# Attention phase of a fused four-phase block: a new timetable for scores, projections, transposes and loads

## What was changed

The scores for the maxima run 22 steps ahead of the turned scores where they ran 32: the prologue has 22 steps, and the last ten steps of scores of batch 7 fall into body 7. Dense products are issued two a step (Q, output) or four a step (K and V) where they were issued three and six. The steps of the projections, K's transposes (now in the order of the token tiles), the maxima's turns and the output's turns are new. The maxima are turned in free columns of the second bank of the value products where they were turned in the Q bank, with waits between the two uses. SyncE loads the next context without first waiting for Wo's transposes, which move from before body 0 to its steps 20 to 25; it writes the context's split copies before it transposes them. GpSimd splits Wo after batch 2's x, and splits contexts and x at other steps.

```diff
@@ -409,11 +409,13 @@
     LAG = 3
     BST, BAV, BS, BM = 0, 2, 4, 6
 
-    PQ, PK = (15, 21), (19, 25)
-    TURN0, TURN1 = 27, 0
-    NEG0, NEG1 = 27, 4
-    OTURN, OUT = (5, 6), (7, 11)
+    LEAD = 22
+    Q0, KV0, Q1, KV1 = 19, 25, 28, 2
+    TURN = (30, 0, 6, 8)
+    NEG0, NEG1 = 26, 10
+    OTURN, OUT = (4, 10), (7, 13)
     NORM = LAG + 8
+    MAXB = BAV + 1, (HD0 + 1) * 32
     MOMENTS, DEV, MEAN, NORMED, MOMENTS2, DEV2, MEAN2, NORMED2, CLIP, HIGH, LOW, PLACE = range(12)
     AHEAD = ((0, 2), (1, 3), (4, 5), (6, 7), (8, 10), (9, 11), (13, 14), (15, 16), (17, 18), (19, 22), (20, 23), (21, 24))
 
@@ -423,8 +425,8 @@
 
     NPIECE = 32
     ROUND = 12582912.0
-    SUM_AT = [1, 5, 9, 13, 17, 21, 25, 29]
-    CUT_AT = [1, 6, 11, 17, 23, 28]
+    SUM_AT = [2, 7, 9, 13, 15, 17, 21, 30]
+    CUT_AT = [2, 7, 13, 15, 22, 30]
     LAST_AT = [1, 3, 5, 7, 9, 11, 13, 15, 17, 19, 21, 23, 25, 27]
 
     def front_at(b, n):
...
@@ -497,22 +503,20 @@
                     sp.wait_ge(ev["KV1"], f - 1)
                 for t in range(2):
                     sp.wait_ge(c_lo, 2 * f + t + 1)
+                    rows = slice((2 * f + t) * P, (2 * f + t + 1) * P)
+                    sp.dma_start(ctx_hi[rows, :], fcut[:, t, 0, :]).then_inc(c_wr, 16)
+                    sp.dma_start(ctx_lo[rows, :], fcut[:, t, 1, :]).then_inc(c_wr, 16)
                     cols = slice(t * P, (t + 1) * P)
                     sp.dma_start_transpose(CTh[:, :, f % 2, cols], fcut[:, t, 0, :]).then_inc(c_tp[f % 2], 16)
                     sp.dma_start_transpose(CTl[:, :, f % 2, cols], fcut[:, t, 1, :]).then_inc(c_tp[f % 2], 16)
-                for t in range(2):
-                    rows = slice((2 * f + t) * P, (2 * f + t + 1) * P)
-                    sp.dma_start(ctx_hi[rows, :], fcut[:, t, 0, :]).then_inc(c_wr, 16)
-                    sp.dma_start(ctx_lo[rows, :], fcut[:, t, 1, :]).then_inc(c_wr, 16)
-
-            def place_x(f):
+
+            def place_x(f, t):
...
-            sp.wait_ge(o_tp, 16 * 2 * KC)
+            place_x(2, 0)
+            place_x(2, 1)
             for b in range(B):
                 f = b + 3
-                if f < B:
-                    load_ctx(f)
                 for n in range(NS):
-                    if b + 1 < B and n == 0:
-                        place_q(b + 1, 1)
-                    if b + 2 < B and n == PQ[1] + KC + 1:
-                        place_q(b + 2, 0)
-                    if b and n == NEG1 + 1:
+                    if f < B and n == 0:
+                        load_ctx(f)
+                    if b + 1 < B and n in (2, 5):
+                        place_q(b + 1, n // 4)
+                    if f < B and n in (25, 30):
+                        place_x(f, n // 30)
+                    if n == NEG1 + 1:
                         place_maxima(b, 1)
-                    if f < B and n == 10:
+                    if f < B and n == 14:
                         place_ctx(f)
+                    if b == 0 and n in (20, 21, 24, 25):
+                        r = n % 4 + n // 23 * 2
+                        sp.wait_ge(o_lo, r + 1)
+                        sp.dma_start_transpose(woh[:, :, r * P:(r + 1) * P], cut4[:, r, 0, :]).then_inc(o_tp, 16)
+                        sp.dma_start_transpose(wol[:, :, r * P:(r + 1) * P], cut4[:, r, 1, :]).then_inc(o_tp, 16)
                     if b + 1 < B and n == NEG0 + 1:
                         place_maxima(b + 1, 0)
-                    if f < B and n == 22:
-                        place_x(f)
                     g, k = front_at(b, n)
                     if k == PLACE:
                         place_front(g)
...
                 if b == 0:
                     pe.wait_ge(k_bhi, 1)
                     pe.wait_ge(k_bias, 16)
                 nc.tensor.matmul(dst, ones2[:, :], bias[:, bias_of[what]], start=False, stop=True).then_inc(ev[n], 1)
 
-            def q_of(b, tt, ks=range(KC)):
-                if ks[0]:
+            def q_of(b, tt, at=range(3 * KC)):
+                if at[0]:
                     pass
                 elif tt:
                     wait("lq0", b)
                 elif b:
                     pe.wait_ge(x_tp[b % 2], xt_count(b))
                     pe.wait_ge(ev["cq"], 4)
-                if tt == 0 and b >= 2 and ks[0] == 0:
-                    wait("nc", b - 2, 2, 2)
-                if tt == 0 and b >= 3 and ks[0] == 0:
-                    wait("x0", b - 3)
-                project(bank[BM][:, :], XTh, XTl, wqh, wql, b, tt, f"Q{tt}", "q", ks)
-
-            def kv_of(b, tt, ks=range(KC)):
-                if ks[0]:
+                    if b == 2:
+                        wait("lq1", 1)
+                    if b >= 3:
+                        wait("x0", b - 3)
+                project(bank[BM][:, :], XTh, XTl, wqh, wql, b, tt, f"Q{tt}", "q", at)
+
+            def kv_of(b, tt, at=range(3 * KC)):
+                if at[0]:
                     pass
+                elif tt and b:
+                    wait("ck", b, 2, 4)
                 elif tt:
                     wait("lv0", b)
                 else:
...
@@ -712,8 +726,14 @@
 
             def turn_maxima(b, h):
                 wait("nm", b, h + 1, 2)
+                if h:
+                    wait("ON", b, 2, G0 // 2)
+                elif b:
+                    wait("ON", b - 1, 4, G0 // 2)
+                to, c = MAXB
                 for tt in range(2):
-                    last = nc.tensor.transpose(bank16(BM)[0:2 * QT, tt * P:(tt + 1) * P], nmx[:, h, tt, :], ident16[:, :])
+                    last = nc.tensor.transpose(bank16(to)[0:2 * QT, c + tt * P:c + (tt + 1) * P], nmx[:, h, tt, :],
+                                               ident16[:, :])
                 last.then_inc(ev["nt"], 1)
 
             def turned_scores(b, par, n):
@@ -736,6 +756,10 @@
                 g, i = head(n)
                 if n % 8 == 0:
                     wait("ON", b, g // 2 + 1, G0 // 2)
+                    if n == 8:
+                        wait("nc", b, 2, 2)
+                    if n == 24 and b + 1 < B:
+                        wait("nc", b + 1, 1, 2)
                 wait("L", b, n + 3, NS)
                 into = bank[BAV + g // 2 % 2]
                 for kc in range(2):
...
@@ -822,27 +846,21 @@
                 for tt in range(2):
                     turn_q(0, tt, h)
                     turn_k(0, tt, h)
-            for m in range(NS):
-                if m in (6, 12):
-                    q_of(1, m // 12)
-                if m in (9, 15):
-                    kv_of(1, m // 15)
-                if m == 18:
-                    wait("lq1", 1)
+            for m in range(LEAD):
+                scores(0, 0, m)
+                if 0 <= m - 5 < 6:
+                    q_of(1, 0, range(2 * m - 10, 2 * m - 8))
+                if 0 <= m - 11 < 3:
+                    kv_of(1, 0, range(4 * m - 44, 4 * m - 40))
+                if m == 17:
                     turn_maxima(0, 0)
-                if m in (22, 26):
-                    turn_k(1, (m - 22) // 4, 0)
-                scores(0, 0, m)
-            wait("nc", 0, 1)
-            turn_maxima(0, 1)
+                if m + NS - LEAD >= Q1:
+                    q_of(1, 1, range(2 * (m + NS - LEAD - Q1), 2 * (m + NS - LEAD - Q1) + 2))
+                if m + NS - LEAD == TURN[0]:
+                    turn_k(1, 0, 0)
             pe.wait_ge(k_ch, 3)
 
             def body(b, par, more, more2):
-                if b == 4:
-                    wait("ck", b + 1, 2, 4)
-                    pe.wait_ge(t_part, 1)
-                    nc.tensor.matmul(bank[BM + 1][:, 0:2], ones[:, :], sums[:, :], start=True,
-                                     stop=True).then_inc(t_tot, 1)
                 for n in range(NS):
                     if n == 0:
                         wait("lv0", b)
@@ -852,44 +870,51 @@
                         times_v(b, n - LAG)
                     elif b:
                         times_v(b - 1, NS + n - LAG)
-                    if more:
-                        scores(b + 1, 1 - par, n)
-                        if n in (TURN1 + 1, TURN1 + 3):
-                            if b == 4 and n == TURN1 + 1:
-                                pe.wait_ge(t_red, 1)
-                            turn_k(b + 1, (n - TURN1) // 2, 1)
-                    if b and n == NEG1:
-                        if b >= 2:
-                            wait("x0", b - 2)
+                    if n + LEAD < NS:
+                        scores(b, par, n + LEAD)
+                    elif more:
+                        scores(b + 1, 1 - par, n + LEAD - NS)
+                    if n == NEG1:
                         turn_maxima(b, 1)
+                    if more and n == NEG0:
+                        turn_maxima(b + 1, 0)
                     for tt in range(2):
                         if b and n == OTURN[tt]:
-                            if tt and more:
-                                wait("ck", b + 1, 4, 4)
-                            if tt == 0:
```

(191 more changed lines are left out.)

52 lines of the change are left out of this document (26 added, 26 removed).

## What the kernel has to compute

```python
x = x + jnp.tanh(g_xattn[0]) * _L0_xattn_ref(_layernorm(x, axis=-1), ctx_2048, mask_SxS2_bc0, mask_BxS2_bk0, ...)

def _L0_xattn_ref(X, encoder_output, causal_mask, padding_mask, Wq, bq, Wk, bk, Wv, bv, Wo, bo):
    HID, H, G = (512, 32, 8)        # 32 query heads, 8 groups of K and V, 16 elements a head
    q = X @ Wq.T + bq
    k = encoder_output @ Wk.T + bk
    v = encoder_output @ Wv.T + bv
    ...
    scores = jnp.einsum('bgrqd,bgkd->bgrqk', q, k) / jnp.sqrt(jnp.float32(HD))
    scores = jnp.where(causal_mask[None, None, None, :, :], -jnp.inf, scores)
    scores = jnp.where(padding_mask[:, None, None, None, :], -jnp.inf, scores)
    w = jax.nn.softmax(scores, axis=-1)
    out = jnp.einsum('bgrqk,bgkd->bgrqd', w, v)
    out = out.reshape(b, H, LQ, HD).transpose(0, 2, 1, 3).reshape(b, LQ, HID)
    return out @ Wo.T + bo
```

## Baseline

| what | value |
|---|---|
| median, lowest, highest of three runs | 1706.85, 1700.0, 1707.5 us |
| the profiled execution: time, span | 1705.33 us, 1703.6 us |
| instructions | 29481 |
| TensorE busy (share of the span) | 1569.8 us (92%) |
| VectorE | 977.7 us (57%) |
| ScalarE | 706.0 us (41%) |
| GpSimd | 824.0 us (48%) |
| low part of the probabilities (GpSimd, L1130) | 256 times 1169 ns |
| exponentials (ScalarE, L1016 and L1017) | 256 times 604 and 607 ns |
| maxima (VectorE, L1221) | 256 times 687 ns |

### Profiler output for the unedited kernel

The page is one execution under the profiler, slowest core; times in us unless marked ns, Lnnn a source line. Parts: engine busy times, 40 slices in busy tenths (PEclk is TensorE's granted clock), DMA queues, the critical chain, the costliest instruction groups (busy, mean ns, idle before and its releaser), DMA issues. The chain is left out here.

```text
span 1703.6 us, 29481 instructions
## 1 busy us (share of the span) xinstructions
PE 1569.8 (92%) x10954; PEld 845.8 (50%) x10954; DVE 977.7 (57%) x1964; ACT 706.0 (41%) x1311; POOL 824.0 (48%) x853
## 2 busy tenths in 40 slices
PE   5768999999777999989999999999999999999998
PEld 3346666666543444435665653444444444444443
DVE  5646656778845999964466553376654333322246
ACT  3168888788874555542223222121111111133321
POOL 3367878877972555452444235353352452022234
PEclk9879999999878999999999999999999999999999
DMA  6756555544342555443454426464463565277956
GB/s 172 193 114 135 117 120 101 132 101 95 75 102 56 121 112 121 91 90 72 96 124 100 93 50 158 102 155 105 90 152 75 131 141 100 64 189 188 199 142 195
DMA packets 483203, 203.13 MB, mean 119 GB/s; under 512 B 424524, under 2 KB 447534, under 8 KB 483064
## 3 DMA queue, kind: packets, MB, share of 16 engines
q1 hardware_dynamic: 477384, 182.65, 48.5%
q0 software_dynamic: 5680, 18.62, 4.3%
HBM read 77.17 MB, written 22.81 MB: 59 GB/s over the span
## 5 line engine op out<-in xcount | busy, mean ns | idle before, releaser
L1130 POOL TENSOR_TENSOR a_pl<-a_prob,a_ph 128x512 f16<-128x512 f32 x256 | 295.3, 1169 | 72.5 <-ACT a_prob L1017 71.5
L1221 DVE TENSOR_REDUCE a_mx<-bank 128x2 f32<-128x512 f32 x256 | 173.4, 687 | 98.9 <-PE bank L709 97.3
L140 PE MATMUL bank<-XTh,d_whs 128*128 128x512 f16 x512 | 194.8, 380 | 4.0 <-PEq L89 2.4
L142 PE MATMUL bank<-XTh,d_wls 128*128 128x512 f16 x512 | 194.8, 380 | 0.0
L141 PE MATMUL bank<-XTl,d_whs 128*128 128x512 f16 x512 | 194.6, 380 | 0.0
L1016 ACT ACTIVATE a_ph<-bank 128x512 f16<-128x512 f32 x256 | 154.7, 604 | 66.1 <-PE bank L730 52.6
L2410 POOL CAST d_cut<-d_raw 128x512 f16<-128x512 f32 x90 | 57.2, 636 | 227.2 <-DMA d_raw<-in_L_ffn_sw 144.4
L1017 ACT ACTIVATE a_prob<-bank 128x512 f32<-128x512 f32 x256 | 155.5, 607 | 0.0
L2330 DVE TENSOR_TENSOR d_hid<-d_hid,bank 128x512 f32<-128x512 f32 x64 | 43.9, 686 | 170.5 <-PE bank L142 166.7
L2321 ACT ACTIVATE d_hid<-bank 128x512 f32<-128x512 f32 x64 | 38.2, 597 | 205.5 <-PE bank L142 205.5
L747 PE MATMUL bank<-a_v,a_ph 128*128 128x17 f16 x1024 | 104.7, 173 | 19.1 <-POOL a_pl L1130 18.7
(11 more groups left out here) (351 smaller groups left out, 3969.7 us busy)
## 6 DMA issues: line engine op xcount, KB each, us to landing
d_raw<-in_L_ffn_w SPq DMA_DIRECT2D x48, 256.0 KB, 3.0
d_raw<-in_L_ffn_sw SPq DMA_DIRECT2D x42, 256.0 KB, 3.0
made<-e_y SPq DMA_DIRECT2D x39, 256.0 KB, 2.5
a_stage<-in_L_ffn_w_fc SPq DMA_DIRECT2D x32, 256.0 KB, 2.9
a_stage<-in_L_ffn_w_proj SPq DMA_DIRECT2D x32, 256.0 KB, 3.1
a_fbuf<-in_ctx SPq DMA_DIRECT2D x16, 256.0 KB, 3.4
rows<-f_cut SPq DMA_DIRECT2D x16, 256.0 KB, 2.4
out_x<-X SPq DMA_DIRECT2D x16, 256.0 KB, 2.5
```

What stands on the lines that cost most here:

```text
L140: nc.tensor.matmul(out_ap, lhi, rhi, start=first, stop=False)
L142: return nc.tensor.matmul(out_ap, llo, rhi, start=False, stop=last_one)
L1130: nc.gpsimd.tensor_tensor(pl[:, n % NP, :], prob[:, (b * NS + n) % NR, :], ph[:, n % NP, :], ALU.subtract).then_inc(ev["L"], 1)
L1221: nc.vector.tensor_reduce(mx[:, h, :, HPG * (g % GH) + i], bank[BS + m % 2][:, :].rearrange("p (t k) -> p t k", t=2), AX_X, ALU.max)\
```

## On the chip

The kernel now needs 1.5% less time.

| | median | range |
|---|---|---|
| before | 1706.43 us (4 runs) | 1700.0 to 1707.5 |
| changed | 1678.18 us (4 runs) | 1674.87 to 1684.04 |

The ratio is 0.9846, with a 95% interval of 0.9806 to 0.9886: about 26 us less, between 19 and 33 us; the two medians differ by 28.2 us. The profiled executions have spans of 1703.6 and 1673.9 us. One execution of the kernel before, among those beside which the experiments were measured, took 3991.0 us, is counted as slow and is in no ratio.

What follows compares the result with a forecast made beforehand. The prediction took TensorE to bound the attention phase's middle bodies and VectorE the prologue. Its terms, 11 + 2 + 7 - 2 + 5 = 23 us less than 1706.9, gave 1684 us, range 1669 to 1700.

Steps and rivals of the forecast that it cites:

- The hole in body 0: Body 0: TensorE's 12.0 us wait, from GpSimd waiting for batch 3's context behind Wo's transposes, goes; 11 us less.
- the clock behind it: Body 0: the granted clock, 0.59 in the hole and 0.74 in the 14 us after, recovers; about 2 us less.
- The shorter prologue: Ahead of body 0, bound by VectorE: ten maxima at 687 ns fewer; 7 us less.
- 2 us charged in body 7: Body 7: the ten maxima come back beside ScalarE and GpSimd; 2 us more for what collides.
- In the middle 5 us net: Middle bodies: some 9 us saved on two TensorE waits, about 4 us lost in the value bank; 5 us less.
- 9 us from the waits for the turned maxima and for K's transposes: Middle bodies: most of TensorE's 7.5 us ahead of K's transposes and part of 7.8 us behind maxima's DMA saved.
- 4 us of a new handshake: Middle bodies: value products wait for ScalarE's copy out of the value bank, 15 times 0.3 us; about 4 us more.
- Spreading the dense products: Middle bodies: with K's turns spread too, should save most of one TensorE wait and part of another, some 9 us.

Runs made afterwards that it cites:

- the first experiments: Kernel before with context load ahead, 0.9992; changed kernel with Wo's transposes put back, 0.9908, scores 23 steps ahead, 0.9761, or dense products bunched, 0.9879.

## Looking back

### Why the sum came out and which of its terms did not hold

The time fell by about 26 us (ratio 0.9846; medians 1706.4 and 1678.2 us). The main cause is a shorter filling of the pipeline at the start of the attention phase: in the traces 25.5 of the 29.7 us that the span lost lie ahead of body 1. Body 0 starts 10.5 us earlier, and takes 48.2 us where it took 63.2. Bodies 1 to 3 give 9.0 us, the later ones and the rest of the kernel take back 4.8.

**The hole in body 0 was forecast as a term of 11 us, and 2 us for the clock behind it.** Body 0, the work on the first batch, lost 14.9 us and its clock went from 0.82 to 1.00, so the size holds. Its ground, that GpSimd's wait for one load behind Wo's transposes is dropped, does not hold in full. In the changed kernel, with Wo's transposes alone put back ahead of the context's load, the time rose by 11.4 us and TensorE stood 9.1 us again. But in the kernel before, with the load alone moved ahead, the time was 1702.1 us against 1704.1 us, ratio 0.9992 (0.9971 to 1.0014), and with the transposes also moved into steps 20 to 25, as the change has them, 0.9989 (0.9966 to 1.0011). The hole was not the wait for one load alone, but the order of a queue that is nearly full: eight transposes of Wo and four of Q, at about 1.27 us each, stood in one block ahead of something that another engine needed. There was room for all of them: in body 0 the queue issues 25 transposes in both kernels, and in the changed one its rows fill about 45 of the 48.2 us, with no wait of TensorE over 1.8 us. Moved alone, it came up as ScalarE's 4.4 us behind a weight piece, or as TensorE's 7.3 us behind the DMA of the turned maxima. Of the kernels run here it was gone only in those where the transposes of Q and x (steps 2 and 5, 25 and 30) and the maxima have new places too; which of these it needs was not tried apart. The Trainium skill, in "DMA: Bandwidth & Descriptors", section "Latency and other measured facts", warns that two transposes in flight on different queues corrupt each other. A second queue for them was not tried here, and no run shows it.

**The shorter prologue was forecast as 7 us, ten maxima at 687 ns on VectorE, with 2 us charged in body 7, the work on the last batch.** It was 10.5 us at the start of body 0, so this term was too small, and 1.8 us in body 7. The window in which VectorE was read as busy for 21.6 of 26.1 us runs 6 us into body 0; from 62.00 to 82.24 us it was busy for 17.1 of 20.2. From the negated maxima of the first half (both kernels at about 66.3 us) to body 0 it was 16.0 us before and 5.4 us after. With 25 steps ahead instead of 22 it was 7.0 us in the one execution measured, some 0.55 us a step, so ten steps at that price are 5 to 6 us, and the rest of the 10.5 us is the new order: the moments of batch 2 stand earlier, and the second copy of K's transposes and the second turn of the maxima stand in body 0. That share is worked out, not run by itself. The new order also made a wait of its own, on VectorE at 52.85 us, behind GpSimd's deviation (the kernel before had one of 6.8 us there, behind TensorE); whether the prologue would be shorter without it was not tried:

```profile
...
52.85 0.16 DVE L1206 SCALAR_TENSOR_TENSOR a_nmean<-a_mv,a_rstd 128x2 f32<-128x2 f32 x1 [5.74 <-POOL a_rstd L1080]
...
```

**In the middle 5 us net were forecast: 9 us from the waits for the turned maxima and for K's transposes, less 4 us of a new handshake, in which the value products wait for ScalarE's copy out of the value bank.** This step failed, in its sizes and in its place. The gains came and were larger: in the middle bodies the two waits, 7.5 and 7.8 us before, were nothing and 1.5 us in the changed kernel. The 4 us, 15 times an estimated 0.3 us, stood on no row, and no trace bears them out: TensorE has no wait behind that copy in the changed kernel. The loss sat one semaphore earlier, in a wait that the sum put at nothing: with scores 22 steps ahead, step 26 (and 10) turns maxima whose sixteenth was computed in the step just before, and TensorE stood 17.8 us in all, fourteen times, for VectorE to negate them. With 23 steps ahead the wait was 0.2 us and the time 1663.1 us, ratio 0.9761 (0.9732 to 0.9790), 15 us below the changed kernel. So the term of 4 us cost nothing, and one that was not in the sum cost about 15. The estimate had asked which buffer is shared, and not how old the operand is when it is asked for.

**What hid this was the clock, which the sum gave to body 0 alone.** Bodies 1 to 6 together still gave 7.3 us, for which 5 were forecast. In bodies 1 to 3 TensorE was busy 147.0 us before and 140.5 us after with the same matmuls, at clocks of 0.94 to 0.96 and of 0.97 to 1.00. In the kernel before the clock fell mostly at the seams of its bodies. Windows around one of them, where TensorE had waited 1.54 us at 244.96 and 2.64 us at 250.88 us:

```profile
...
244.00:250.00 6.00, 3.28 (x64) 2.91 (x64) 5.39 (x11) 4.70 (x11) 4.23 (x5) 1.00 1.05 116
250.00:256.00 6.00, 5.12 (x62) 3.69 (x63) 1.87 (x3) 3.29 (x8) 3.17 (x3) 0.72 0.89 208
256.00:262.00 6.00, 4.72 (x83) 3.94 (x82) 5.89 (x15) 5.75 (x14) 5.35 (x6) 1.00 0.96 139
...
252.00:253.00 1.00, 1.00 (x5) 0.47 (x4) 0.20 (x1) 0.71 (x2) 0.21 (x1) 0.50 0.83 281
...
```

And of the changed kernel around a wait of 1.76 us at 212.17 us, where the clock does not fall:

```profile
...
206.00:212.00 6.00, 4.42 (x60) 2.86 (x57) 3.79 (x6) 5.34 (x10) 6.00 (x6) 1.00 0.15 45
212.00:218.00 6.00, 5.83 (x82) 4.38 (x83) 3.78 (x10) 4.49 (x12) 4.13 (x6) 1.00 0.21 48
...
```

The Trainium skill, in "TensorE: Matmul & The Clock Gate", section "What's actually happening", says that the clock is either 1.2 or 2.4 GHz. The trace agrees: from 252 to 254 us, right behind the wait of 2.64 us, the granted clock is 0.50, the lower of the two, and from 255 us on it is 1.00 again, so the 0.72 of the window above is a mixture of both. Spreading the dense products, which the prediction gave part of the middle's gain to, is not the reason: with the products bunched again bodies 1 to 3 took 151.7 us at a clock of 1.00, against 151.9 us. The maxima turned in the value bank do part of it: alone, in the kernel before, they took bodies 1 to 3 from 160.9 to 154.1 us in one trace, but its ten executions had no shorter time (ratio 1.0019, 0.9995 to 1.0043). Which part moved the clock in the whole change is thus only indicated, and stays open.

In sum, 23 us forecast and 26 measured agree, but not because each term did, and that the misses cancel is luck. In the traces, whose spans differ by 29.7 us, the start of the phase up to body 1 gave 25.5 us where 20 were counted, body 7 and the rest of the kernel took back 3.1 where 2 were charged, and bodies 1 to 6 gave 7.3 us where 5 were counted: by a clock that was not counted, and against a loss of some 15 us that stood nowhere in the sum.

### What to carry to other kernels

Where one queue issues the loads and transposes of a whole phase, count its issue time for a body against the body's time. Here it filled 45 of 48 us; taking one wait out of such a queue moved the hole twice, and only a new timetable for all of its users removed it. When a lead is shortened, ask of each consumer how many steps old its operand is: one step more, from 22 to 23, was worth 15 us, more than half of what the whole change gave, and with two more than that the one execution measured took 1688.2 us, 25 us longer, with new waits behind the transposes of K. A sum that comes out right is no proof of its terms; the waits after the change show which of them failed.

### What was not expected of the hardware

A DMA transpose took 1.27 us of issue on SyncE's queue in the median of every trace (1.19 to 3.6 us in this phase), so that eight for a weight that is needed a body later took 10 to 11.5 us of the queue. And one trace can show a gain that the median lacks: executions of one kernel differed by 15 us (1696.2 to 1710.8 us with the load alone moved) and by 17.5 us (1697.8 to 1715.3 us, the kernel before beside the first experiments), as much as some of the parts studied here.
